# Moving three table-tail subtractions from GpSimd to VectorE in an embedding tower

## The diff under test

The three subtractions move from GpSimd's list of instructions to VectorE's: block 2 behind mask 1, block 3 behind mask 3, block 4 behind mask 6. Operands and buffers stay as they are. Each block has a semaphore of its own for its tails.

```diff
-TAILS_AT = {4: 2, 6: 3, 10: 4}
...
-        tails_made = sem("tails_made")
+        tails_made = [sem(f"tails_made{b}") for b in range(WHOLE, HOT)]
...
         @block.gpsimd
         def _(pool):
-            def cut_tail(b):
-                pool.wait_ge(heads_made, b - WHOLE + 1)
-                nc.gpsimd.tensor_tensor(tails[:, b % 2, :, :], raw[:, cut_tiles(b), :], heads[:, b % 2, :, :].bitcast(F32),
-                                        ALU.subtract).then_inc(tails_made, 1)
-
...
-                        if at in TAILS_AT:
-                            cut_tail(TAILS_AT[at])
...
-                    pe.wait_ge(tails_made, b - WHOLE + 1)
+                    pe.wait_ge(tails_made[b - WHOLE], 1)
...
+            def cut_tail(b):
+                dve.wait_ge(heads_made, b - WHOLE + 1)
+                nc.vector.tensor_tensor(tails[:, b % 2, :, :], raw[:, cut_tiles(b), :], heads[:, b % 2, :, :].bitcast(F32),
+                                        ALU.subtract).then_inc(tails_made[b - WHOLE], 1)
+
...
             mask(0)
             mask(1)
+            cut_tail(2)
             build_one_hot(3)
             mask(2)
             build_one_hot(4)
             mask(3)
+            cut_tail(3)
             build_one_hot(5)
             mask(4)
             build_one_hot(6)
             mask(5)
             build_one_hot(7)
             mask(6)
+            cut_tail(4)
             build_one_hot(8)
             mask(7)
             build_one_hot(9)
```

## The computation

```python
e = jnp.stack([tbl_0[ids[:, 0]], ..., tbl_39[ids[:, 39]]], axis=1)      # (2048, 40, 32)
iidx, jidx = jnp.triu_indices(40, k=1)                                  # 780 pairs
z = jnp.einsum('bpd,pde,bpe->bp', e[:, iidx, :], bilinear_matrices, e[:, jidx, :])
h = jnp.concatenate([z, dense_ctx], axis=1)                             # 796 wide
h = jnp.maximum(h @ W_top1 + b_top1, 0.0)
h = jnp.maximum(h @ W_top2 + b_top2, 0.0)
y = h @ W_top3
```

## Baseline

| what | before |
|---|---|
| time, median of 3 executions (range) | 147.67 us (147.18 to 147.69) |
| time of the profiled execution | 147.84 us |
| its span, slowest core (all cores) | 145.6 us (139.8 to 145.6) |
| TensorE matmul busy | 119.6 us, 82% |
| VectorE busy | 85.4 us, 59% |
| GpSimd busy | 48.6 us, 33% |
| ScalarE busy | 22.1 us, 15% |
| the three tails on GpSimd | 10.3 us, 3,441 ns each |
| the 40 gathers on GpSimd | 38.1 us, 953 ns each |

### One profiled run, no edit

One profiled execution on the slowest core, in us unless ns is written; L12 is line 12 of the kernel. 1 busy time (PEld: TensorE's weight loads), 2 busy tenths in 40 slices (PEclk: granted clock), 3 DMA queues, 4 the chain that ended last, 5 costly groups with the idle time before them and its releaser, 6 DMA issues.

```text
span 145.6 us, 2691 instructions; the slowest of 8 cores (139.8 to 145.6 us)
## 1 busy us (share of the span) xinstructions
PE 119.6 (82%) x1172; PEld 77.4 (53%) x1172; DVE 85.4 (59%) x80; ACT 22.1 (15%) x37; POOL 48.6 (33%) x47
## 2 busy tenths in 40 slices
PE   6999994391786798887787789796789978889894
PEld 5877692480753444543443464553347744347580
DVE  2537699057043559986968961925897407985000
ACT  3226426001011000001100111020010020100152
POOL 2304909849544350554140455553410000000000
PEclk9999999779689559999999999999999999999999
DMA  3999920007500019100276000000000000000000
GB/s 44 273 271 307 331 82 9 0 9 245 201 9 9 9 35 435 53 9 10 8 236 209 9 9 9 9 9 6 7 14 0 0 4 0 0 4 0 0 0 0
DMA packets 4880, 10.48 MB, mean 72 GB/s; under 512 B 1373, under 2 KB 2822, under 8 KB 4614
## 3 DMA queue, kind: packets, MB, share of 16 engines
q1 hardware_dynamic: 3396, 9.64, 20.4%
q0 software_dynamic: 1280, 0.66, 3.4%
q10 hardware_dynamic: 194, 0.03, 0.1%
HBM read 10.32 MB, written 0.00 MB: 71 GB/s over the span
## 4 chain that ended last, share of the span: by engine, by line
PE 41%; DVE 18%; DMA 14%; issue 13%; POOL 9%; ACT 3%; DVEq 0%
PE t_ps L371 18%; DVE prod L597 18%; DMA E<-in_tbl,idx 12%; PE x_ps L392 7%; POOL E L286 5%; POOL tails L271 5%; PE z_ps L383 3%; PE t_ps L478 2%; PE x_ps L399 2%; PE t_ps L330 2%; ACT X L490 2%; PE t_ps L331 1%; PE t_ps L392 1%; PE x_ps L352 1%; DMA idx<-in_ids 1%
## 5 line engine op out<-in xcount | busy, mean ns | idle before, releaser
L597 DVE TENSOR_TENSOR prod<-t_ps,X 128x1024 f32<-128x1024 f32 x45 | 53.4, 1221 | 26.0 <-issue 18.2
L286 POOL DMA_INDIRECT E<-in_tbl,idx x40 | 38.1, 953 | 57.2 <-DMA E<-in_tbl,idx 48.4
L371 PE MATMUL t_ps<-X,W 32*128 32x256 f32 x420 | 33.5, 420 | 12.4 <-DVE prod L597 11.1
L371 PEld LDWEIGHTS t_ps<-X,W 32*128 32x128 f32 x420 | 21.2, 193 | 26.1 <-issue 12.9
L383 PE MATMUL z_ps<-prod,picks 128*32 128x256 f32 x420 | 30.6, 396 | 0.1
L383 PEld LDWEIGHTS z_ps<-prod,picks 128*32 128x32 f32 x420 | 11.7, 111 | 15.0 <-issue 5.0
L330 PE MATMUL t_ps<-one_hot,heads 128*128 128x256 f32 x36 | 11.8, 348 | 8.0 <-POOL tails L271 8.0
L556 DVE TENSOR_TENSOR one_hot<-t_ps,cols 128x1536 fp32r<-128x1536 f32 (+1 forms) x10 | 15.2, 1539 | 2.4 <-PE t_ps L297 2.4
L568 DVE SCALAR_TENSOR_TENSOR picked<-ways,cols,t_ps 128x512 f32<-128x512 f16 x10 | 7.4, 744 | 15.3 <-PE t_ps L331 11.2
L330 PEld LDWEIGHTS t_ps<-one_hot,heads 128*128 128x128 f32 x36 | 8.7, 243 | 8.9 <-issue 8.6
L490 ACT ACTIVATE X<-x_ps 128x256 f32<-128x256 f32 x10 | 3.8, 382 | 59.0 <-PE x_ps L352 38.4
(11 more groups left out here) (40 smaller groups left out, 52.1 us busy)
## 6 DMA issues: line engine op xcount, KB each, us to landing
W<-in_w SPq DMA_DIRECT2D x2, 1280.0 KB, 7.5
prod<-in_hot SPq DMA_DIRECT2D x3, 768.0 KB, 8.7
hot<-in_hot SPq DMA_DIRECT2D x2, 512.0 KB, 6.0
w<-in_w SPq DMA_DIRECT2D x2, 512.0 KB, 5.8
w<-in_w SPq DMA_DIRECT2D x1, 1024.0 KB, 5.6
E<-in_tbl,idx POOLq DMA_INDIRECT x40
W<-in_w SPq DMA_DIRECT2D x1, 640.0 KB, 15.6
W<-in_w SPq DMA_DIRECT2D x1, 320.0 KB, 13.4
```

Of the source, the lines that this page charges most:

```text
L286: pool.indirect_dma_start(out=E[:, e, bt, s * EMB:(s + 1) * EMB], out_offset=None, in_=tables[f], in_offset=bass.IndirectOffsetOnAxis(ap=i ...
L371: last = pe.matmul(t_ps[:, bank_of(q, a), h, :], W[rows, g, :], X[rows, GROUPS[g][1], :], start=True, stop=True)
L597: nc.vector.tensor_tensor(product[:, 2 * part:2 * part + 2, :, :], t_ps[:, slot:slot + 2, :, :], target, ALU.mult).then_inc(multiplied, 1)
```

## Measured

The edit saved 3.0% of the run time.

The kernel took 143.39 us (median of 4 executions, 142.31 to 143.86), against 147.68 us for the kernel before on the same chip. The ratio is 0.9696 with a 95% interval of 0.9607 to 0.9786: faster by some 4.3 us, where 6.3 had been forecast. The ratio leaves out two executions in a slower state, 153.88 us of the kernel before and 143.86 of the kernel after. In the profiled executions (147.84 us before, 142.94 after) the span of the slowest core fell from 145.6 to 141.2 us; it is core 6 in both. Over the eight cores the span fell by 3.4 us on average, and on core 3 it rose, from 139.8 to 140.7 us.

The account below looks back on a forecast made before the run. The prediction took TensorE's 8 us of waiting for tails to hold up the look-ups, with VectorE their limit afterwards. The last mask 6.6 us earlier, 6.3 kept, gave 147.67 - 6.3 = 141.4 us, range 138.6 to 143.9.

Parts of the forecast that it names:

- a tail takes VectorE 1.7 us: In the look-ups, each moved subtraction was put at 1.7 us on VectorE, 5.1 in all, half of what GpSimd needs.
- the first tail would cost VectorE's row about 0.5 us: In VectorE's look-up work, the first tail was to delay the mask at 18.2 us by 0.5, past some idle time.
- VectorE becomes the limit of the look-ups: After the change VectorE was to run tails, one-hots (1.7 us apart) and masks (0.65) almost without a gap.
- 8 us of waiting for tails 3 and 4 and none for the first: In the look-ups, TensorE idled 4.02 and 3.95 us for two late tails; the first, ending at 18.5 us, cost nothing.
- the heads ready when VectorE reached them: In the look-ups, VectorE was to find the heads its subtractions need ready when it came to them.
- the sum's 6.6 us for the look-ups: VectorE's tails, one-hots and masks added from 18.75 us: last mask near 35.4 instead of 42.07 us; 6.3 of 6.6 kept.
- move forward whole: The product loop behind the look-ups needs only weights and gathers with slack, so it should start and end 6.3 us earlier.
- fewer gaps would spare the half clock at 50 to 60 us: Clock there was 0.76, later 1.00; fewer idle gaps might spare up to 3 us, gaps that VectorE leaves might keep it.
- The rival of 149 us: VectorE's 5.1 us delay one-hots, TensorE runs short bursts at low clock, loop starts no earlier: about 149 us; slower 0.05.

## Afterwards

### Why the prediction was right in direction and 2 us too far

**Main cause.** The kernel is 4.3 us faster because TensorE no longer waits for tails made by GpSimd, 4.02 and 3.95 us on the slowest core. Those waits came from where the subtractions stood in GpSimd's list, behind gathers whose DMA it awaits. GpSimd's timeline of the kernel before, slowest core, shows the waits ahead of the second and third tail (24.10 and 33.86 us):

```profile
21.87 0.96 POOL L286 DMA_INDIRECT E<-in_tbl,idx  x1 [3.35 <-DMA E<-in_tbl,idx]
...
31.65 0.95 POOL L286 DMA_INDIRECT E<-in_tbl,idx  x1 [1.75 <-DMA E<-in_tbl,idx]
```

With the subtractions left on GpSimd at 3.4 us each and only moved forward in its list, the wait shrank to 0.61 us on the slowest core and the look-ups ended at 32.5 us on average (40.9 before, 36.8 with the change). The rival, that GpSimd's gathers and with them the loads came earlier, is out: with the gathers held as late as before by waits alone the kernel still took 143.15 us.

**What held.** That a tail takes VectorE 1.7 us: 1.755. That the first tail would cost VectorE's row about 0.5 us: with the first tail back on GpSimd mask 3 came 5.51 or 5.52 us behind mask 1, with it on VectorE 6.11 us on the slowest core, and the time was 143.20 us against 143.39. That VectorE becomes the limit of the look-ups: from 15 to 25 us it was busy without a break on the slowest core, and with the tails left out altogether the look-ups ended 5.1 us earlier still and the kernel took 140.29 us.

**What held on the slowest core alone.** The forecast took 8 us of waiting for tails 3 and 4 and none for the first. On the seven other cores TensorE had waited 5.35 to 7.39 us in all, 6.6 on average over the eight, and two of them had waited 1.4 us for the first tail as well. The forecast also had the heads ready when VectorE reached them; for the first tail three cores idled 2.0 to 2.5 us until they were, and three others 0.2 to 0.3 us.

**The step that failed: the sum's 6.6 us for the look-ups, which measured 3.9 on the slowest core and 4.1 on average.** The forecast had the last mask go from 42.07 to 35.4 us. The 42.07 was the slowest core's alone; over the eight cores it was 40.86, so 1.2 us of the term had never been there for most of them. The 35.4 was about right for five cores (34.9 to 36.5), but three came at 38.0 to 38.2, the slowest core among them. From mask 3 to the last mask the sum had about 16.6 us; the five took 16.8 to 17.7, the three 19.2 to 19.4. On the slowest core TensorE had idled for 1.58 us before the one-hot behind tail 3, its clock fell to half at about 24.5 us, and VectorE waited 2.2 us for look-ups; the five others had the same gap and kept the full clock until 30 us and longer.

**The loop did not move forward whole,** as the forecast had it. It took 0.7 us more on average, 86.4 to 91.2 us by core, where it had taken 86.4 to 90.1. On core 3, which was done with the look-ups 3.9 us earlier, it took 4.8 us more, and that core gained nothing. Part of this is the clock: the loops of 86.4 us are those without a fall in them. The forecast held open that fewer gaps would spare the half clock at 50 to 60 us. That stretch rose from 0.76 to 0.91 on the slowest core, but 45 to 50 us sank from 0.80 to 0.50: the fall moved forward with the loop. Look-ups without a fall gave no time back either: with TensorE's gaps filled no core fell there, all fell at the start of the loop, and the kernel took 143.38 us. So the fall in the look-ups is not what the forecast lost at the end of the kernel; a core that is spared it there tends to pay for it in the loop (with the gathers held none fell in the look-ups, and seven of eight did in the loop). What else lengthens some loops, 0.3 to 1 us at a time between about 65 and 103 us at full clock, both before and after, stays open.

**The rival of 149 us** did not come: VectorE's 5.3 us fell partly into its idle time (1 us or more of the first tail on most cores), and the rest stayed below the 8 us that went.

### What to carry to other kernels

Before moving work from a slow engine to a fast one, see whether the slow engine is late because of its speed or because of what stands ahead of the work in its list. Here the place made all but 0.6 us of a wait of 8. Size a term by that row on all cores: the slowest core's row promised 1.2 us more than the average core had. And look for what bounds the next stage: here, look-ups that ended another 5 us earlier, with the tails left out, gave 3.1 us. Where they ended 4 us earlier because the tails stood sooner in GpSimd's list, the gathers paid for it: TensorE then waited for gathered rows, and the kernel as a whole took 145.26 us.

### What the runs showed of the hardware

VectorE and GpSimd got in each other's way. In the kernel before, and in the two runs without a subtraction on VectorE, no gather issue but the first on a core took GpSimd over 0.96 us. In the change one took 2.45 us when it began 0.12 us after VectorE's tail: it ended at 16.44 us, 0.81 us behind the tail. It was so on all cores: 15 of the 16 gather issues that began during a tail took 1.36 to 2.54 us and ended 0.81 to 0.83 us behind it (the sixteenth began in the last 0.1 us of its tail), while those that had begun before a tail kept their 0.94 us. The other way round, with subtractions left on GpSimd as well, a tail of 1.75 us took 4.97 us where GpSimd had started a gather issue just before and a subtraction right after, and it ended 1.62 us behind that subtraction. VectorE's one-hots, with one large operand in PSUM, took 1.75 us beside GpSimd's work and without it.

The Trainium skill, in SBUF — State Buffer, section Who interferes with whom, says that a VectorE instruction with two inputs in SBUF contends with a GpSimd instruction that reads SBUF, and that the contention is an exclusive lock. The subtraction against the subtraction agrees: all five tails that ran into one of GpSimd's ended 1.62 or 1.63 us behind it. The same section tells of a test in which an instruction of this kind did not hold up the DMAs that GpSimd issues; here it did (2.45 us against 0.95), and the measurement decides.

The granted clock fell on some cores and not on others after the same idle piece: all eight cores idled 1.58 or 1.59 us before the same look-up; three were at half clock by 26 us, and the five others still at full clock at 30 us. With the same gap and the gathers held back, none fell there.
